# A multi-stage embedding, landmark-attention and soft-mixture kernel: setup order, landmark entrance and attention order rewritten

### What does this kernel compute?

```python
h = einsum('bnd,ed->bne', patches(x), W) + b                            # 16 image tokens
emb = word[word_ids] + seg[seg_ids] + posi[posi_ids] + modal[modal_ids] + npi[npi_ids]
emb += concat(sin(t_age * w[0] + b), t_age * w0 + b0) + concat(sin(t_delay * ...), ...)
h = concat([h, layer_norm(emb) * gamma + beta], axis=1)                 # 528 tokens
# attention, 12 heads of 16, 64 landmarks
x = layernorm(h); q, k, v = split(x @ w_qkv.T)
ql, kl = means of 9 rows of q, k
a1, a2, a3 = softmax(q @ kl.T), softmax(ql @ kl.T), softmax(ql @ k.T)
h = h + (a1 @ (pinv6(a2) @ (a3 @ v))) @ w_proj.T + b_proj
# experts
xn = l2norm(layernorm(h)); logits = xn @ l2norm(phi)
d, c = softmax(logits, tokens), softmax(logits, experts)
xs = d.T @ xn; ys = gelu(xs @ w1 + b1) @ w2 + b2                        # per expert
h = h + c @ ys
```

### What was edited?

Setup: VectorE and TensorE make the index rows before they turn the weights, so that the gathers of sequence 0 can be issued earlier; the loads are reordered for this and have semaphores of their own. The angles, sines, pair sums and row sum of sequence 0, and the angles of sequence 1, move from the landmark block into the setup block, and GpSimd issues the first four of the twelve remaining gathers of sequence 1 there. Half of the image rows are normalised by ScalarE. Landmark entrance: the sines of sequence 1 come before the first square roots and not behind them. Attention: score tile 3 and the router's transposes go ahead of the projection's second half on TensorE and VectorE, ScalarE's evacuations follow; the inverse square root of the token norms is seeded by ScalarE (Ln, Exp) and refined by one Newton step in place of three on VectorE, and the scaled rows are written by ScalarE (two tiles) and VectorE (three) in place of ScalarE alone. What is computed stays the same.

```diff
...
+def sum_rows(nc, gp, c, b, odd):
+    gp.wait_ge(c.paired, b + 1)
+    rows = c.got[:, odd:odd + TT]
+    nc.gpsimd.tensor_tensor(c.emb[:], rows[:, :, 0, :], rows[:, :, 1, :], ALU.add).then_inc(c.halfway, 1)
+    gp.wait_ge(c.sined, b + 1)
+    gp.wait_ge(c.halfway, 3 * b + 1)
+    nc.gpsimd.tensor_tensor(c.emb[:], c.emb[:], c.whole[:, :, 0, :], ALU.add).then_inc(c.halfway, 1)
+    gp.wait_ge(c.halfway, 3 * b + 2)
+    nc.gpsimd.tensor_tensor(c.emb[:], c.emb[:], c.whole[:, :, 1, :], ALU.add).then_inc(c.halfway, 1)
+    gp.wait_ge(c.halfway, 3 * b + 3)
+    nc.gpsimd.tensor_tensor(c.emb[:, :, H - 1], c.emb[:, :, H - 1], c.linear[:, bass.ds(b * TT, TT)], ALU.add).then_inc(c.emb_in, 1)
...
+def angles(nc, c, ch, b, lo, hi):
...
+def pair_rows(nc, ve, c, b):
+    ve.wait_ge(c.ahead_in, b * AHEAD_IN + AHEAD_IN)
+    ve.wait_ge(c.others_in, b * OTHERS_IN + OTHERS_IN)
+    rows = c.got[:, bass.ds(b % 2, TT)]
+    nc.vector.tensor_tensor(rows[:, :, 0:2, :], rows[:, :, 0:2, :], rows[:, :, 2:4, :], ALU.add).then_inc(c.paired, 1)
...
+            sp.sem_inc(c.emb_in, ONE)
+            sp.dma_start(c.const[:], t["const"]).then_inc(ids_in, 16)
+            sp.dma_start(tokw[:], t["L0_tok_W"].rearrange("(k p) f -> p k f", k=2)).then_inc(weights_in, 16)
+            sp.dma_start(img, t["x"].rearrange("b c h w -> (b c) (h w)")).then_inc(img_in, 16)
+            sp.dma_start(wq[:], t["L0_attn_w_qkv"].rearrange("(k p) f -> p k f", k=6)).then_inc(weights_in, 16)
+            sp.dma_start(wp[:], t["L0_attn_w_proj"].rearrange("(k p) f -> p k f", k=2)).then_inc(weights_in, 16)
             sp.wait_ge(zeroed, 3)
             for k, name in enumerate(("age", "delay")):
                 load(c.turns_w[:, k, 0:H - 1], spread(t[f"L0_txt_{name}_w"][0], P))
                 load(c.turns_b[:, k, 0:H - 1], spread(t[f"L0_txt_{name}_b"], P))
+            load(phi[:], t["L0_ffn_phi"].rearrange("(k p) n o -> p k (n o)", k=2))
...
             sp.wait_ge(dve, SETUP_DVE["pair_rows"])
-            sp.dma_start(c.pair_dram, pair_rows[:]).then_inc(pairs_stored, 16)
...
+            sp.dma_start(c.pair_dram, pair_rows_[:]).then_inc(pairs_stored, 16)
+            sp.wait_ge(loaded, LOADED)
...
             gather_rows(gp, c, t, 0, OTHERS[0], c.others_in)
             gp.wait_ge(c.ahead_in, AHEAD_IN)
             gather_rows(gp, c, t, 1, AHEAD[1], c.ahead_in)
+            sum_rows(nc, gp, c, 0, 0)
+            nc.gpsimd.tensor_tensor(tmp_gp[:], c.const[:, 0:1], c.const[:, 0:1], ALU.add)
+            gather_rows(gp, c, t, 1, OTHERS[1][0:1], c.others_in)
...
-            te.wait_ge(weights_in, 16 * 4)
+            te.wait_ge(ids_in, IDS_IN)
+            te.wait_ge(dve, SETUP_DVE["ids"])
+            for k in range(4):
+                nc.tensor.transpose(ps[:, 2, M * k:M * k + M], idf[:, k, :], c.ident[0:NT, 0:NT])
+            for k in range(2):
+                last = nc.tensor.transpose(ps[:, 3, M * k:M * k + M], taus[:, k, :], c.ident[0:NT, 0:NT])
+            last.then_inc(pe, 1)
+            nc.tensor.matmul(ps[0:MODAL * SEG, 4, 0:H], c.const[0:MODAL + SEG, C_PICK:C_PICK + M], tables[:],
+                             start=True, stop=True).then_inc(pe, 1)
...
+            te.wait_ge(weights_in, 16 * 3)
...
-            te.wait_ge(dve, SETUP_DVE["ids"])
...
-                             start=True, stop=True).then_inc(pe, 1)
+            for i in range(4):
+                te.wait_ge(act, i + 1)
+                for j in range(4):
+                    g = 4 * i + j
+                    if g >= 2:
+                        te.wait_ge(act, 4 + g - 1)
...
             te.wait_ge(dve, SETUP_DVE["phi_sq"])
...
+            sc.wait_ge(img_in, 16)
             for i in range(4):
...
+            rounds(nc, sc, c, 0)
+            sines(nc, sc, c, 0)
+            sc.wait_ge(dve, SETUP_DVE["shift"])
+            for k in range(B // 2, B):
+                ins = nc.scalar.activation(hn_img[:, k, :], c.h_img[:, k, :], ACT.Identity, bias=nshift[:, k:k + 1], scale=rstd[:, k:k + 1])
+            ins.then_inc(act, 1)
...
+            v.wait_ge(ids_in, IDS_IN)
+            for k, size in enumerate((VOCAB, NPI, POS, MODAL, SEG)):
+                ch(nc.vector.tensor_scalar(below[:, k, :], ids[:, k, :], 0.0, float(size), ALU.is_lt, ALU.mult))
...
+            ch.link(nc.vector.scalar_tensor_tensor(idf[:, 3, :], idf[:, 3, :], float(SEG), idf[:, 4, :], ALU.mult, ALU.add))
+            mark("ids")
+            v.wait_ge(pe, 1)
+            ch(nc.vector.tensor_copy(c.idx[:], ps[:, 2, 0:4 * NT].rearrange("p (k n) -> p k n", k=4)))
+            ch.link(nc.vector.tensor_copy(c.tau[:], ps[:, 3, 0:2 * NT].rearrange("p (k n) -> p k n", k=2)))
+            v.wait_ge(pe, 2)
+            ch(nc.vector.tensor_copy(pair_rows_[:], ps[0:MODAL * SEG, 4, 0:H]))
+            mark("pair_rows")
             for k in range(6):
-                v.wait_ge(pe, k + 1)
+                v.wait_ge(pe, 3 + k)
                 ch(nc.vector.tensor_copy(tokwT[:, k, :], ps[:, k % 2, 0:H]))
...
             v.wait_ge(loaded, LOADED)
-            for k, size in enumerate((VOCAB, NPI, POS, MODAL, SEG)):
...
+            ch(nc.vector.tensor_scalar(c.turns_w[:], c.turns_w[:], 1.0 / TWO_PI, None, ALU.mult))
+            ch.link(nc.vector.tensor_scalar(c.turns_b[:], c.turns_b[:], 1.0 / TWO_PI, None, ALU.mult))
+            angles(nc, c, ch, 0, 0, 8)
             ch.link(nc.vector.tensor_tensor(phi_sq[:], phi[:], phi[:], ALU.mult))
...
             ch.link(nc.vector.tensor_scalar(c.linear[:], c.tau[:, 0, :], lin_w[:, 0:1], lin_w[:, 2:3], ALU.mult, ALU.add))
             ch.link(nc.vector.scalar_tensor_tensor(c.linear[:], c.tau[:, 1, :], lin_w[:, 1:2], c.linear[:], ALU.mult, ALU.add))
             ch.link(nc.vector.tensor_scalar(c.linear[:], c.linear[:], lin_w[:, 3:4], None, ALU.add))
-            ch(nc.vector.tensor_scalar(c.turns_w[:], c.turns_w[:], 1.0 / TWO_PI, None, ALU.mult))
...
-            v.wait_ge(pe, 16)
+            v.wait_ge(pe, 32)
             ch.link(nc.vector.tensor_scalar(tmp2[:], ps[:, 5, 0:NE], 1e-24, None, ALU.max))
             y = sb("phi_rn", [P, NE])
...
                     ch(nc.vector.tensor_tensor(c.phin[:, k, NE * j:NE * j + NE], phi[:, k, :], y[0:K2, :], ALU.mult))
+            fractions(nc, v, c, 0)
...
+            pair_rows(nc, v, c, 0)
             from_stats(nc, ch, stats, mv, rt, ve, B, 1e-5)
             rsqrt(nc, ch, rstd[:], rt[:], ve[:])
-            for k in range(B):
+            ch(nc.vector.scalar_tensor_tensor(nshift[:], mv[:, :, 0], -1.0, rstd[:], ALU.mult, ALU.mult))
+            mark("shift")
+            for k in range(B // 2):
                 ch(nc.vector.tensor_scalar(hn_img[:, k, :], c.h_img[:, k, :], mv[:, k, 0:1], rstd[:, k:k + 1], ALU.subtract, ALU.mult))
...
+            v.wait_ge(c.sined, 1)
+            angles(nc, c, ch, 1, 0, 8)
+LOADED, IDS_IN = 16 * 14, 16 * 10
+SETUP_DVE = dict(ids=16, pair_rows=19, qkv=31, proj=33, phi_sq=43, embed=63, shift=124, hn_img=132)
...
+            gather_rows(gp, c, t, 1, OTHERS[1][1:], c.others_in)
+            gather_ahead(2, 0)
+            with gp.Fori(0, B // 2 - 2) as pair:
+                for odd in (1, 0):
+                    b = 2 * pair + 2 - odd
+                    sum_rows(nc, gp, c, b, odd)
                     gather_others(b + 1, 1 - odd)
                     gather_ahead(b + 2, odd)
-            sum_rows(B - 2, 0)
-            gather_others(B - 1, 1)
-            sum_rows(B - 1, 1)
+            for b in (B - 3, B - 2, B - 1):
+                sum_rows(nc, gp, c, b, b % 2)
+                if b < B - 1:
+                    gather_others(b + 1, 1 - b % 2)
+                if b < B - 2:
+                    gather_ahead(b + 2, b % 2)
...
-            rounds(0)
-            sines(0)
+            rounds(nc, sc, c, 1)
+            sines(nc, sc, c, 1)
             sc.wait_ge(cleared, 4)
             tables()
             roots(0, 0)
-            rounds(1)
             roots(1, 0)
             normalise(0)
             keep(0)
-            sines(1)
-            tables()
             with sc.Fori(0, B - 2) as b:
                 turn(b, True, True)
             turn(B - 2, True, False)
...
-            angles(0, 0, 8)
-            fractions(0)
+            nc.vector.memset(eps[:, 0:1], EPS[0]).then_inc(cleared, 1)
+            nc.vector.memset(eps[:, 1:2], EPS[1]).then_inc(cleared, 1)
             nc.vector.memset(hnT[:], 0.0).then_inc(cleared, 1)
             nc.vector.memset(c.landk[:, :, 0:1, :], 0.0).then_inc(cleared, 1)
-            nc.vector.memset(eps[:, 0:1], EPS[0]).then_inc(cleared, 1)
-            nc.vector.memset(eps[:, 1:2], EPS[1]).then_inc(cleared, 1)
-            pair_rows(0)
-            ve_.wait_ge(sined, 1)
-            angles(1, 0, 8)
-            ve_.wait_ge(emb_in, ONE + 1)
+            fractions(nc, ve_, c, 1)
+            ve_.wait_ge(c.emb_in, ONE + 1)
             moments(0, 0, emb)
-            fractions(1)
             embed(0)
-            pair_rows(1)
+            pair_rows(nc, ve_, c, 1)
```

(154 more changed lines are left out.)

113 lines of the change are left out of this document (30 added, 83 removed).

### What did one profiled run look like?

The page is one execution under the profiler, slowest core; times in us unless marked ns, Lnnn a source line. Parts: engine busy times, 40 slices in busy tenths (PEclk is TensorE's granted clock), DMA queues, the critical chain, the costliest instruction groups (busy, mean ns, idle before and its releaser), DMA issues. The chain is left out here.

```text
span 1481.8 us, 36885 instructions
## 1 busy us (share of the span) xinstructions
PE 1218.2 (82%) x13672; PEld 882.6 (60%) x13672; DVE 1019.0 (69%) x2744; ACT 732.3 (49%) x1566; POOL 464.5 (31%) x542
## 2 busy tenths in 40 slices
PE   5219999999999999799998788998898897676766
PEld 3106767667766777699996455555565555333334
DVE  3857998999899985666656588888888886111115
ACT  2125676777767765345543455555655654211110
POOL 2477776777777720221201111101101100000000
PEclk9657999999999999899998899999999998798788
DMA  5112223222222211000000401001001003499997
GB/s 105 38 43 71 76 74 92 62 73 78 78 83 68 76 33 40 24 24 11 17 25 26 153 19 33 22 18 33 22 19 33 22 18 131 162 420 423 423 420 250
DMA packets 53192, 142.24 MB, mean 96 GB/s; under 512 B 8226, under 2 KB 30151, under 8 KB 48967
## 3 DMA queue, kind: packets, MB, share of 16 engines
q1 hardware_dynamic: 34902, 112.22, 20.6%
q0 software_dynamic: 12288, 25.18, 6.8%
q10 hardware_dynamic: 5920, 3.64, 0.8%
HBM read 118.94 MB, written 22.07 MB: 95 GB/s over the span
## 5 line engine op out<-in xcount | busy, mean ns | idle before, releaser
L722 PE MATMUL psum<-lm_k,lm_ql 128*128 128x64 f32 (+1 forms) x384 | 116.1, 432 | 9.6 <-ACT lm_p L911 9.6
L701 PE MATMUL psum<-lm_hnT,late_room 96*128 96x288 f32 (+1 forms) x384 | 105.4, 419 | 18.4 <-ACT lm_hnT L828 18.4
L1477 PE MATMUL psum<-const,ex_w 128*128 128x128 f32 x480 | 72.0, 289 | 36.4 <-ACT ex_w L1655 32.4
L722 PEld LDWEIGHTS psum<-lm_k,lm_ql 128*128 128x128 f32 x384 | 65.8, 193 | 59.3 <-issue 59.3
L1660 ACT ACTIVATE ex_w<-ex_w 128x768 f32<-128x768 f32 (+1 forms) x80 | 67.0, 838 | 68.0 <-DVE ex_w L1774 68.0
L911 ACT ACTIVATE lm_p<-psum,lm_small 128x576 f32<-128x576 f32 x96 | 70.8, 738 | 50.3 <-DVE lm_small L1035 48.8
L701 PEld LDWEIGHTS psum<-lm_hnT,late_room 96*128 96x128 f32 x384 | 71.4, 196 | 34.7 <-issue 20.4
L1773 DVE TENSOR_REDUCE at_neg<-psum 128x12 f32<-128x768 f32 (+1 forms) x80 | 75.8, 947 | 18.8 <-PE psum L1468 12.7
L1477 PEld LDWEIGHTS psum<-const,ex_w 128*128 128x128 f32 x480 | 55.6, 146 | 54.0 <-ACT ex_w L1655 44.7
L1231 PE MATMUL psum<-pi_r,pi_q 64*64 64x80 f32 (+1 forms) x2304 | 83.9, 226 | 4.3 <-DVE pi_r L1283 4.2
L1250 ACT ACTIVATE pi_q<-psum 128x480 f32<-128x480 f32 x96 | 54.7, 570 | 65.0 <-PE psum L1224 65.0
(11 more groups left out here) (299 smaller groups left out, 3222.6 us busy)
## 6 DMA issues: line engine op xcount, KB each, us to landing
ex_w<-in_L_ffn_w SPq DMA_DIRECT2D x32, 2304.0 KB, 18.7
q_rows<-lm_q SPq DMA_DIRECT2D x16, 528.0 KB, 2.9
ex_w<-q_rows SPq DMA_DIRECT2D x16, 528.0 KB, 3.5
attn_rows<-lm_x SPq DMA_DIRECT2D x16, 192.0 KB, 3.1
pi_x_in<-attn_rows SPq DMA_DIRECT2D x16, 192.0 KB, 2.6
out<-h SPq DMA_DIRECT2D x16, 192.0 KB, 2.3
out<-h ACTq DMA_DIRECT2D x16, 192.0 KB, 2.5
router_rows<-at_CT SPq DMA_DIRECT2D x16, 132.0 KB, 2.3
```

The lines of the kernel that those rows point to most:

```text
L701: last = nc.tensor.matmul(ps[:, bank(product), 0:width], c.wT[:, e, lo:lo + P], hnT[:, e, c0:c0 + width], start=(e == 0), stop=(e == 1))
L722: last = nc.tensor.matmul(ps[:, bank(f"sim3_{p}") + c0 // 512, 0:n], ql[:, 2 * p:2 * p + 2, :], src[:, c0:c0 + n], start=True, stop=True)
L1477: last = nc.tensor.transpose(out[:, P * p:P * p + P], e1[:, k, HW * p:HW * p + HW], c.ident)
```

### How fast was the old version?

| | us |
|---|---|
| time, median of 3 (1484.56 to 1485.17) | 1485.04 |
| the profiled execution's own time | 1483.79 |
| its span, first to last instruction | 1481.8 |
| busy: TensorE / VectorE / ScalarE / GpSimd | 1218.2 / 1019.0 / 732.3 / 464.5 |
| busy of 20 us, 60 to 80 us: TensorE / VectorE / ScalarE / GpSimd | 0.00 / 16.22 / 7.25 / 9.02 |
| busy of 20 us, 80 to 100 us: TensorE / VectorE / ScalarE / GpSimd | 0.00 / 10.99 / 0.66 / 16.40 |
| busy of 220 us, 200 to 420 us: TensorE / VectorE / ScalarE / GpSimd | 204.53 / 199.14 / 158.70 / 165.53 |
| busy of 470 us, 710 to 1180 us: TensorE / VectorE / ScalarE / GpSimd | 416.65 / 359.31 / 253.21 / 62.48 |

### Faster or slower?

Faster: a run takes 4.3% less time than it did.

The time after is 1421.18 us, the median of 4 runs (1415.24 to 1422.45), against 1484.80 us for the kernel before in 4 runs. The ratio is 0.9565 with a 95% interval of 0.9537 to 0.9593: about 64 us faster. The profiled execution has a span of 1418.6 us (1481.8 before).

The account below looks back on a forecast made before the run. The prediction took two stretches, the way to the landmark turns and the attention turns, each as bound by a chain that crosses engines. It summed 1485 - 26 (entrance) - 16 (attention) = 1443 us, range 1424 to 1462.

Parts of the forecast that it names:

- The attention gain of 1.1 us a turn, 16 us in all: Attention block: shorter waits and moved or split work save 1.1 us a turn, 16 us over 15 turns.
- The waits that it counted on: Attention turn: VectorE's waits of 0.81 us for score tile 3 and 1.35 us for the output products.
- the saved Newton steps are given back to the wait for Ln and Exp: Attention turn: VectorE's saved Newton steps are given back waiting for ScalarE's Ln and Exp; no separate size.
- The entrance, 26 us: Ahead of the landmark turns: earlier gathers and sines let turn 0 start near 87 us, 26 us less.
- 27 were forecast, from 60 to 87: Landmark entrance: setup block ends near 60 us and turn 0 starts near 87 us.
- the setup's own VectorE work keeps its length and the block ends near 60 us: Setup: sequence 0's row sum ends inside it, its own VectorE work is no longer, its end stays near 60 us.
- The first gather, put near 20 us: Setup: with indices first, the first gather is issued near 20 us, against 27.87 us before.
- the landmark turns would not swallow the gain: Landmark turns and what follows: no slack there to swallow the 26 us gained at the entrance.
- The way to end slower: Attention: late Ln and Exp hold VectorE 2.5 us a turn (40 us); entrance returns only 20; about 1505 us; slower chance 0.06.

### Why was the prediction right in direction and too small?

The main cause of the 64 us is the attention block: with its change alone the kernel took 1437.54 us, 47 less than before. A turn fell from 27.89 to 24.77 us, and three things make that up, the first two measured where the clock held. The new order gives 1.99 us (25.90 us a turn with the order alone and TensorE kept busy in its wait). The inverse square root seeded by ScalarE and the split scaling give 0.99 us when they stand alone (26.90 us a turn) and 1.13 on top of the order (25.90 to 24.77). And each part removes a wait of TensorE that the other leaves: with the order alone TensorE waited 1.97 us for the scaled rows, the clock fell to half behind that wait, the turn took 27.1 us or more, and the kernel took 1487.16 us, no faster than before. With the wait filled by transposes that nothing reads the same kernel took 1454.87 us, so there the clock is shown to be the cause. With the inverse square root and the scaling alone a wait of 1.78 us ahead of transposed probabilities stayed as it was, the clock fell in six of fourteen turns, and the kernel took 1473.95 us. In the full change no wait in the loop is longer than 0.82 us, and the clock stood at 1.00 in every turn; the 0.81 us that are left ahead of the scaled rows' transposes end with VectorE's copy out of the bank that these write, and the rows are done before it. That the clock holds because both waits are gone is read from the traces; only the one wait was tested. Of the second part, what the seed by ScalarE gives and what the split scaling gives were not run apart.

Point by point:

- The attention gain of 1.1 us a turn, 16 us in all, was the step that failed most: it was 3.12 us a turn and 47 us. The waits that it counted on did go (0.81 us for score tile 3, 1.35 us for the output products); they alone are more than 1.1 us, and the prediction gives no working for the smaller figure. TensorE's clock is no term of it. What it also left out was that VectorE's two router subtractions were long only because GpSimd multiplied the keys beside them: 1.30 and 0.77 us in a turn of the kernel before, 0.43 and 0.21 after. With nothing changed but the key products put behind them, a turn took 26.44 us where the clock held, 1.45 less. The new order moves the subtractions away from the key products; some of the gain goes again, since the scaling of the router's rows now runs beside GpSimd's copies of the residual rows (0.56 and 0.39 us against 0.42 and 0.20; read from the trace).
- That the saved Newton steps are given back to the wait for Ln and Exp was half right: eight steps, which follow each other at 0.20 us, went (1.6 us), 1.24 us of waiting came, and 0.94 us of scaling came to VectorE, while ScalarE's scaling fell from 2.30 to 0.98 us and so ends earlier.
- The entrance, 26 us, was the other mis-sized term: turn 0 began 14.9 us earlier, and the entrance is worth 16.4 us in the time. From the start of the landmark block on the count held (28.7 us to turn 0; 27 were forecast, from 60 to 87). The false step was that the setup's own VectorE work keeps its length and the block ends near 60 us. It ended 10.3 us later than before, because the work that was moved into it, put at nothing, did not fall into VectorE's idle time: VectorE was busy 9.72 us longer up to the scaling of the image rows, and idle as long as before (24.01 against 23.71 us). The moved angles, fractions and pair sum of sequence 0 took 2.72, 1.75 and 1.73 us, and three small steps of the image statistics took 0.74, 1.71 and 1.66 us beside GpSimd's row sum, where they took 0.21, 0.16 and 0.16 before. The first gather, put near 20 us, came at 23.32, since the index rows could begin only when the last of their ten loads had landed at 15.38 us; the pair sum behind the gathers waited for none of them. This split is read from the trace and was not tested by a run of its own.
- That the landmark turns would not swallow the gain was right: 14.9 us at the first turn, 14.6 at the last.
- The way to end slower, with VectorE standing 2.5 us longer in every turn behind ScalarE's evacuations, did not come: it stood 1.24 us, and the eight steps had been longer than that.

The two errors had opposite signs (31 us too little in attention, about 10 too much in the entrance). That they partly cancel is luck, and with it the total missed its range by only 3 us.

### What carries over to other kernels?

A gain that is counted only in the work of the busiest engine can vanish: when the other engines get faster, look at what TensorE then waits for, and read the granted clock turn by turn. Here two changes that are worth 0 and 11 us alone were worth 47 together, since each left a wait that the other removes. A short VectorE instruction that takes three times as long as its equal elsewhere in the trace is to be laid beside GpSimd's timeline before anything else. Work that is moved into an earlier block is free only if it falls into idle time of the engine that does it: here VectorE stayed idle for 24 us of the setup, and the block grew by about as much as the work on VectorE did.

### What did the runs show of the hardware?

GpSimd slows VectorE in some pairs of instructions and not in others. In a turn of the kernel before, a subtraction of 1.30 us on VectorE began at 948.20 us, 0.25 us after a key product of 1.28 us on GpSimd, and ended 0.27 us after it; both its inputs lie in SBUF.

```profile
947.95 1.28 POOL L1410 TENSOR_TENSOR ex_w<-const,landk 128x512 f32<-128x512 f32 x1 [1.77 <-PE psum L1468]
...
948.20 1.30 DVE L1857 TENSOR_TENSOR at_eC<-at_rt,at_negC 128x256 f32<-128x256 f32 x1
```

With the key products put behind it, the same subtraction took 0.43 us. Moved beside a score tile's maximum and subtraction, which read PSUM (0.94 and 0.96 us), the key products of 1.27 and 0.73 us cost VectorE nothing.

```profile
1170.07 0.94 DVE L1774 TENSOR_REDUCE at_neg<-psum 128x12 f32<-128x768 f32 x1
1171.05 0.96 DVE L1775 TENSOR_TENSOR ex_w<-psum,at_neg 128x768 f32<-128x768 f32 x1
```

```profile
1170.48 1.27 POOL L1410 TENSOR_TENSOR ex_w<-const,landk 128x512 f32<-128x512 f32 x1 [2.92 <-DVE at_eC L1859]
1171.93 0.73 POOL L1411 TENSOR_TENSOR ex_w<-const,landk 128x256 f32<-128x256 f32 x1 [0.17 <-POOL ex_w L1410]
```

These are VectorE's and GpSimd's rows of the kernel with the key products moved, from one stretch of time. The Trainium skill, "SBUF — State Buffer", section "SBUF: two separate sides", says that the pair of ports that both engines share is held for a whole instruction, and that a VectorE instruction with two inputs in SBUF contends with a GpSimd instruction that reads SBUF. The rows agree: 1.30 us against 0.43 us for the same subtraction, and no loss beside the two instructions that read PSUM.

What a fall of TensorE's clock costs depends on which products it hits. In the kernel before it fell in most turns behind a wait of 1.79 us for ScalarE, and six transposes took 1.45 us instead of 0.88 in the turn of this row, but a turn took 27.89 us with such a fall (0.94) and without it (1.00).

```profile
953.75 1.45 PE L1477 MATMUL psum<-const,ex_w 128*128 128x128 f32 x6 [1.79 <-ACT ex_w L1655]
```

A wait of this length does not always bring a fall: in the turn from 1105.24 us TensorE stood idle for 1.79 us twice at a clock of 1.00. With the new order alone the fall hit the products that VectorE waits for next, and cost 1.3 us a turn at a mean of 0.94 (27.16 against 25.90) and 6.7 us at 0.77 (32.58). Around the turn of 32.58 us the clock stayed at 0.50 from 1100 to 1118 us, though TensorE was busy for all of the 18 us. The 25.90 us are those of the kernel whose wait was filled.
